# First transfers issued from two engines, one magnitude sum on ScalarE, and the query weights made ternary by two comparisons

**Profile.** One profiled execution on the slowest core, in us unless ns is written; L12 is line 12 of the kernel. 1 busy time (PEld: TensorE's weight loads), 2 busy tenths in 40 slices (PEclk: granted clock), 3 DMA queues, 4 the chain that ended last, 5 costly groups with the idle time before them and its releaser, 6 DMA issues.

```text
span 179.7 us, 4327 instructions; the slowest of 8 cores (176.8 to 179.7 us)
## 1 busy us (share of the span) xinstructions
PE 170.3 (95%) x1540; PEld 149.2 (83%) x1540; DVE 143.4 (80%) x413; ACT 86.7 (48%) x216; POOL 62.3 (35%) x95
## 2 busy tenths in 40 slices
PE   7998996799899999999999999999999999999994
PEld 7997994598788988988989888889898877897784
DVE  0788976978999898999898989897876986835472
ACT  2298799636756355565153244233442525232240
POOL 5003459939882323340161246143321331101000
PEclk9999999659999999999999999999999999999999
DMA  5899996000000000000000000000000000000000
GB/s 173 162 300 305 297 329 208 10 0 4 0 5 0 0 2 4 0 0 4 4 2 2 4 0 0 4 0 0 5 0 0 0 0 4 0 4 2 0 0 29
DMA packets 4116, 8.36 MB, mean 47 GB/s; under 512 B 512, under 2 KB 1920, under 8 KB 3840
## 3 DMA queue, kind: packets, MB, share of 16 engines
q1 hardware_dynamic: 4096, 8.10, 15.2%
HBM read 7.96 MB, written 0.13 MB: 45 GB/s over the span
## 4 chain that ended last, share of the span: by engine, by line
PE 76%; DMA 5%; DVE 4%; SPq 4%; ACT 4%; issue 4%; POOL 1%; DVEq 0%; POOLq 0%; ACTq 0%
PE EX L1091 26%; PE KB L1160 7%; DMA wk_n<-in_wk 5%; PE EX L937 4%; PE TT L1137 3%; PE TT L957 3%; PE GB L1213 3%; PE TT L1013 3%; PE GB L898 2%; PE S L853 2%; PE TT L946 2%; SPq L278 2%; PE TT L981 2%; PE TT L1029 1%; PE TT L1102 1%
## 5 line engine op out<-in xcount | busy, mean ns | idle before, releaser
L1654 DVE SCALAR_TENSOR_TENSOR wout_f<-hb,gates,wout_f 128x256 f32<-128x256 f32 x56 | 28.0, 501 | 2.7 <-issue 0.3
L610 ACT ACTIVATE hb<-EX 128x512 f32<-128x512 f32 x35 | 20.4, 594 | 17.9 <-PE EX L1091 17.0
L1091 PE MATMUL EX<-we_hi,x_hi 128*128 128x512 f32 x68 | 22.2, 408 | 0.0
L1091 PE MATMUL EX<-we_lo,x_hi 128*128 128x512 f32 x68 | 21.4, 395 | 0.0
L1091 PE MATMUL EX<-we_hi,x_lo 128*128 128x512 f32 x68 | 21.3, 395 | 0.0
L1091 PEld LDWEIGHTS EX<-we_hi,x_lo 128*128 128x128 f32 x68 | 12.8, 188 | 3.1
L1091 PEld LDWEIGHTS EX<-we_lo,x_hi 128*128 128x128 f32 x68 | 12.8, 188 | 3.0
L341 POOL TENSOR_TENSOR rs_f<-mv_f,mhalf 128x1 f32<-128x1 f32 x9 | 5.0, 551 | 23.9 <-DVE mv_f L1565 23.9
L1091 PEld LDWEIGHTS EX<-we_hi,x_hi 128*128 128x128 f32 x68 | 11.2, 189 | 1.1
L337 POOL TENSOR_TENSOR r2m<-u,mhalf 128x1 f32<-128x1 f32 x8 | 5.6, 703 | 18.5 <-DVE u L1518 18.5
L840 PE MATMUL S<-ones 128*128 128x128 f32 x72 | 11.0, 320 | 1.0 <-POOL mhalf L294 1.0
(11 more groups left out here) (316 smaller groups left out, 491.5 us busy)
## 6 DMA issues: line engine op xcount, KB each, us to landing
we_f<-in_wexp SPq DMA_DIRECT2D x2, 1024.0 KB, 13.2
wqkv_f<-in_wqkv SPq DMA_DIRECT2D x2, 384.0 KB, 3.7
rw<-in_rows SPq DMA_DIRECT2D x1, 644.0 KB, 16.3
xs<-in_x SPq DMA_DIRECT2D x1, 640.0 KB, 9.7
sbd<-in_wlast SPq DMA_DIRECT2D x2, 256.0 KB, 7.1
kT<-in_wlast SPq DMA_DIRECT2D x2, 256.0 KB, 8.7
c<-in_cst SPq DMA_DIRECT2D x1, 266.5 KB, 6.6
xs<-in_x SPq DMA_DIRECT2D x1, 256.0 KB, 7.2
```

Source lines behind the costliest of these rows:

```text
L610: act.activation(hb[:, g, :], EX[:, g % 2, :], ACT.Gelu_apprx_tanh).then_inc(f_gelu, 1)
L1091: last = pe.matmul(EX[:, g % 2, :], h[:, P * k:P * k + P], w[:, k, group(g)], start=(k == 0 and i == 0), stop=(k == KH - 1 and i == 2))
L1654: dve.scalar_tensor_tensor(out=acc[:, e % 2, :], in0=h, scalar=gates[:, e:e + 1], in1=acc[:, (e + 1) % 2, :], op0=ALU.mult, op1=ALU.add).t ...
```

**Starting point.**

| | us |
|---|---|
| runs | 180.8, 181.91, 182.25; median 181.91 |
| the profiled execution, its time | 181.53 |
| its span on the slowest core (core 3) | 179.7 |
| spans of the other seven cores | 176.8 to 177.8 |
| busy in the span: TensorE, VectorE | 170.3, 143.4 |
| busy in the span: ScalarE, GpSimd | 86.7, 62.3 |

**Reference program.**

```python
def _weight_quant(w):
    scale = 1.0 / jnp.clip(jnp.mean(jnp.abs(w)), 1e-05, None)
    q = jnp.clip(jnp.round(w * scale), -1.0, 1.0) / scale
    return w + jax.lax.stop_gradient(q - w)
...
h = _rmsnorm(x, qkv_norm_w, eps)
qkv = h @ _weight_quant(qkv_w).T
...
x = x + _L0_attn_a_ref(_layernorm(x, axis=-1), ...)
x = x + _L0_ffn_ref(_layernorm(x, axis=-1), ...)
x = x + _L0_attn_b_ref(_layernorm(x, axis=-1), ...)
x = x + _L0_ffn_ref(_layernorm(x, axis=-1), ...)
```

**Change tried.** ScalarE issues six of the transfers (the second half of the first weight matrix, tiles 0 to 2 of the tokens, and the three weights of the fold), SyncE the others, in another order: the second weight matrix now goes ahead of tiles 3 and later. The identity, the small constants and the row of norm weights come as one array, `first`. The magnitudes of the second half are summed by an activation on ScalarE. VectorE centres tile 0 before it computes the mean magnitude, and makes the query weights by comparing them with plus and minus half the mean (two passes, where there were three); the clipping of the key and value weights now stands behind the low part of tile 0. ScalarE turns tile 0 into its high part between the scaling of the keys and that of the values. Ten filling products are left out, and TensorE transposes tile 0 before it sums the magnitudes. The declarations of the new tiles, offsets and semaphores are left out of the diff.

```diff
@@ -264,23 +270,16 @@
 
         @block.sync
         def _(sp):
-            for k in range(KH):
-                sp.dma_start(wqkv_f[:, k, :], wqkv[:, k, :]).then_inc((ld_wqkv0, ld_wqkv1)[k], 16)
-            sp.dma_start(xs[:, 0, :], x_t[:, 0, :]).then_inc(ld_x0, 16)
-            sp.dma_start(ident, cst[:, C_ID:C_ID + P]).then_inc(ld_id, 16)
-            sp.dma_start(sm[:], small).then_inc(ld_sm, 16)
-            sp.dma_start(rw[:, 0:R_B1], rows[:, 0:R_B1].to_broadcast([P, R_B1])).then_inc(ld_norms, 16)
-            sp.dma_start(c[:, C_DIFF:C_END], cst[:, C_DIFF:C_END]).then_inc(ld_c, 16)
-            sp.dma_start(xs[:, 1:3, :], x_t[:, 1:3, :]).then_inc(ld_x1, 16)
+            sp.dma_start(wqkv_f[:, 0, :], wqkv[:, 0, :]).then_inc(ld_wqkv0, 16)
+            sp.dma_start(first[:], small).then_inc(ld_first, 16)
+            sp.dma_start(c[:], cst).then_inc(ld_c, 16)
+            sp.dma_start(wproj_f[:], wproj).then_inc(ld_wproj, 16)
             sp.dma_start(xs[:, 3:NT, :], x_t[:, 3:NT, :]).then_inc(ld_x, 16)
-            sp.dma_start(wproj_f[:], wproj).then_inc(ld_wproj, 16)
-            for to, w in ((bd, bdiag), (wq_n, wq), (wk_n, wk)):
-                sp.dma_start(to[:], w).then_inc(ld_fold, 16)
             for g in range(GROUPS):
                 sp.dma_start(last_row[g], wlast[:, group(g)].to_broadcast([P, 512])).then_inc(ld_last, 16)
             for k in range(KH):
                 sp.dma_start(we_f[:, k, :], wexp[:, k, :]).then_inc((ld_e0, ld_e1)[k], 16)
-            sp.dma_start(rw[:, R_B1:R_END], rows[:, R_B1:R_END].to_broadcast([P, R_END - R_B1])).then_inc(ld_rows, 16)
+            sp.dma_start(rw[:], rows.to_broadcast([P, R_END])).then_inc(ld_rows, 16)
             sp.dma_start(wout_f[:], wout).then_inc(ld_wout, 16)
             sp.dma_start(wv_f[:], wv).then_inc(ld_b, 16)
             sp.dma_start(wo_f[:], wo).then_inc(ld_wo, 16)
@@ -375,7 +374,7 @@
                     product(pair_of(u), kk)
 
             def norm_weights():
-                pool.wait_ge(ld_sm, 16)
+                pool.wait_ge(ld_first, 16)
                 pool.tensor_tensor(norm2[:], sm[:, S_NORM:S_NORM + KH], sm[:, S_PROJN:S_PROJN + KH],
                                    ALU.mult).then_inc(s_norm2, 1)
                 pool.tensor_tensor(wsq[:], sm[:, S_NORM:S_NORM + KH], sm[:, S_NORM:S_NORM + KH],
@@ -481,6 +480,16 @@
 
         @block.scalar
         def _(act):
+            act.dma_start(wqkv_f[:, 1, :], wqkv[:, 1, :]).then_inc(ld_wqkv1, 16)
+            act.dma_start(xs[:, 0, :], x_t[:, 0, :]).then_inc(ld_x0, 16)
+            act.dma_start(xs[:, 1:3, :], x_t[:, 1:3, :]).then_inc(ld_x1, 16)
+            for to, w in ((bd, bdiag), (wq_n, wq), (wk_n, wk)):
+                act.dma_start(to[:], w).then_inc(ld_fold, 16)
+
+            def magnitudes():
+                act.wait_ge(ld_wqkv1, 16)
+                act.activation(tern[:, 1, :], wqkv_f[:, 1, :], ACT.Abs, accum_out=absum[:, 1:2]).then_inc(s_abs1, 1)
+
             def exp_table():
                 act.preload_act_table(ACT.Exp)
 
@@ -490,7 +499,7 @@
 
             def token_decays():
                 act.wait_ge(ld_c, 16)
-                act.wait_ge(ld_sm, 16)
+                act.wait_ge(ld_first, 16)
                 act.activation(lam_k[:], sm[:, S_S:S_S + HEADS], ACT.Exp, scale=c[:, C_REV:C_REV + 1])
                 for k in range(KH):
                     act.activation(lam_q[:, k, :], c[:, C_TT:C_TT + P], ACT.Exp, scale=sm[:, S_DECAY + k:S_DECAY + k + 1])
@@ -519,7 +528,7 @@
                 last.then_inc(s_exp, 1)
 
             def ternary(i):
-                act.wait_ge(s_clipped, i + 1)
+                act.wait_ge(s_clipped, i)
                 if i == 1:
                     act.wait_ge(s_ones, 6)
                 act.activation(wqkv_t[:, :, D * i:D * i + D], tern[:, :, D * i:D * i + D], ACT.Identity,
@@ -674,10 +683,11 @@
             def values_hi():
                 act.wait_ge(ld_b, 16)
                 act.activation(wb_hi[:, :, W_V:W_V + D], wv_f[:], ACT.Copy).then_inc(s_bhi, 1)
+            exp_table()
+            magnitudes()
             scaled_weights(1)
-            exp_table()
+            hi_h(0)
             scaled_weights(2)
-            hi_h(0)
             ternary(1)
             ternary(2)
             token_decays()
@@ -857,7 +867,7 @@
                 if m == 0:
                     pe.wait_ge(s_ones, 1)
                 for i in halves:
-                    pe.wait_ge(s_abs, i + 1)
+                    pe.wait_ge(*((s_abs, 1), (s_abs1, 1), (s_abs, 2))[i])
                     last = pe.matmul((TA, TF)[m][:, 0:1], ones[:], absum[:, i:i + 1], start=(i == halves[0]),
                                      stop=(i == halves[-1]))
                 last.then_inc(s_sum, 1)
@@ -877,7 +887,7 @@
 
             def turn_h(n):
                 if n == 0:
-                    pe.wait_ge(ld_id, 16)
+                    pe.wait_ge(ld_first, 16)
                 since(pe, p_hn, n + 1)
                 since(pe, p_state, p_before(n))
                 for k in range(KH):
@@ -1230,10 +1240,9 @@
             warm_up(4)
             warm_up(6)
             warm_up(6)
+            turn_h(0)
             sum_magnitudes(0)
             warm_up(2)
-            warm_up(10)
-            turn_h(0)
             warm_up(4)
             project(0)
             turn_h(1)
@@ -1427,9 +1436,23 @@
         @block.vector
         def _(dve):
             def magnitudes(i):
-                dve.wait_ge((ld_wqkv0, ld_wqkv1, ld_wproj)[i], 16)
+                dve.wait_ge(ld_wqkv0 if i == 0 else ld_wproj, 16)
                 w = wqkv_f[:, i, :] if i < KH else wproj_f[:].rearrange("p k n -> p (k n)")
                 dve.tensor_reduce(absum[:, i:i + 1], w, AX.X, ALU.add, apply_absolute_value=True).then_inc(s_abs, 1)
+
+            def bounds():
+                count = 3 * D * D
+                dve.wait_ge(s_sum, 1)
+                dve.tensor_scalar(thr[:, 0:1], TA[:, 0:1], -0.5 / count, -0.5e-5, ALU.mult, ALU.min).then_inc(s_thr, 1)
+                dve.tensor_scalar(thr[:, 1:2], TA[:, 0:1], 0.5 / count, 0.5e-5, ALU.mult, ALU.max).then_inc(s_thr, 1)
+
+            def ternary_q():
+                dve.wait_ge(s_thr, 1)
+                dve.tensor_scalar(tern[:, :, 0:D], wqkv_f[:, :, 0:D], thr[:, 0:1], None, ALU.is_lt).then_inc(s_low, 1)
+                dve.wait_ge(s_thr, 2)
+                dve.wait_ge(s_low, 1)
+                dve.scalar_tensor_tensor(out=wqkv_t[:, :, 0:D], in0=wqkv_f[:, :, 0:D], scalar=thr[:, 1:2],
+                                         in1=tern[:, :, 0:D], op0=ALU.is_gt, op1=ALU.subtract).then_inc(s_tern, 1)
 
             def mean_magnitude(m):
                 count = (3, 1)[m] * D * D
@@ -1449,12 +1472,12 @@
                                   ALU.mult, ALU.add).then_inc(s_scaled, 1)
 
             def clipped_weights(i):
-                dve.wait_ge(*((s_scaled, 1), (s_scaled_a, 1), (s_scaled_a, 2), (s_scaled, 2))[i])
+                dve.wait_ge(*((s_scaled_a, 1), (s_scaled_a, 2), (s_scaled, 1))[i - 1])
                 w = part_of(i, tern, tern2)
                 dve.tensor_scalar(w, w, ROUND - 1.0, ROUND + 1.0, ALU.max, ALU.min).then_inc(s_clipped, 1)
 
             def ternary(i):
-                dve.wait_ge(s_clipped, i + 1)
+                dve.wait_ge(s_clipped, i)
                 dve.tensor_scalar(part_of(i, wqkv_t, wproj_t), part_of(i, tern, tern2), ROUND, None,
                                   ALU.subtract).then_inc(s_tern, 1)
 
@@ -1482,11 +1505,11 @@
 
             def centred(n):
                 if n == 0:
-                    dve.wait_ge(ld_norms, 16)
+                    dve.wait_ge(ld_first, 16)
                 since(dve, p_mv, n + 1)
                 since(dve, p_hT, n - 1)
                 dve.scalar_tensor_tensor(out=hn[:, n % 2], in0=xs[:, n, :], scalar=mv_a[:, n, 0:1],
-                                         in1=rw[:, R_QKVN:R_QKVN + D], op0=ALU.subtract, op1=ALU.mult).then_inc(p_hn, 1)
+                                         in1=norm_row, op0=ALU.subtract, op1=ALU.mult).then_inc(p_hn, 1)
 
             def lo_h(n):
                 since(dve, p_hi, n + 1)
@@ -1791,19 +1814,17 @@
                 dve.tensor_tensor(decay[:, 0:8, :], decay[:, 0:8, :], causal.unsqueeze(1).to_broadcast([P, 8, P]),
                                   ALU.mult).then_inc(s_decay0, 1)
             magnitudes(0)
-            magnitudes(1)
             statistics(0)
+            mean_h(0)
+            centred(0)
             mean_magnitude(0)
-            mean_h(0)
-            scaled_weights(0)
-            clipped_weights(0)
-            ternary(0)
-            centred(0)
+            bounds()
+            ternary_q()
+            lo_h(0)
             variances(0, 1)
             value_scales(0, 1, 0)
             clipped_weights(1)
             clipped_weights(2)
-            lo_h(0)
             statistics(1)
             statistics(2)
             mean_h(1)
@@ -2160,7 +2181,6 @@
 def constants(core):
```

(30 more changed lines are left out.)

**Predicted.** TensorE was expected to wait for VectorE, ScalarE and transfers in the first 28 us, then be 95% busy. Landing +2.7, fold wait -1.0 and early gain -0.5 summed to +1.2, giving 183.1 us, range 180.2 to 185.2.

**Outcome.** Run time went up by 2.2%.

| | before | changed |
|---|---|---|
| median, us | 181.36 (179.59 to 182.25) | 185.6 (184.17 to 187.12) |
| ratio | | 1.0224, 95% interval 1.0112 to 1.0335 |
| spans of the cores in the profiled execution | 176.8 to 179.7, median 177.45 | 180.7 to 184.9, median 182.3 |

A forecast was written before the change was run, and what follows sets the result against it.

The forecast's parts named there:

- the opening: The first 28 us, where TensorE waits for VectorE, ScalarE and transfers; a shift there should reach the end almost whole.
- VectorE's wait for that transfer: Statistics of tile 3 need the 640 KB transfer and stand ahead of tile 1's low part, which the second projection needs.
- the same 1.7 us: The second projection was to follow the landing of the 640 KB transfer by 1.7 us, as before.
- a second queue adds no rate: With the DMA engines 98% busy at 316 GB/s before, a second queue was expected to add no rate there.
- I put the landing near 16.8, 2.7 later: The 640 KB transfer, landed at 14.13 before, was to land near 16.8: the +2.7 us term of the sum.
- The 3.3 MB that I counted up to it: The sum moved by the 640 KB transfer's landing, put close to what the old kernel had in at 18.41.
- The 1 us that the slow stretch was to give back: Fewer small packets in the stretch that moved 177 GB/s before might give back 1 us of the landing.
- Minus 1.0 for the wait for the fold weights: After the second projection, the wait of 1.0 us for the fold weights was to go.
- minus 0.5 of the early gain: The first projection was to end about 0.5 us earlier, a gain lost in the wait; counted as -0.5.
- The query products 1 to 1.5 us earlier: In the first projection, two VectorE passes instead of three and one sum on ScalarE were to start them 1 to 1.5 us earlier.

**Why the prediction was wrong: the late tokens landed 4.8 us later and not 2.7, and nothing was given back.**

The forecast was 183.1 us in a range of 180.2 to 185.2, with 0.42 for a time within 1% of before and 0.33 for slower; measured were 185.6, slower by 4.2 us, just outside the range. The main cause is the new transfers. The 640 KB of tokens for tiles 3 and later land at 18.7 us instead of 13.9 (medians of the cores), and VectorE stands idle for them on all eight cores, for 1.4 to 3.3 us, where before it did on three, for 0.3 to 0.9. Their statistics stand in its list ahead of the low part of tile 1, so the second projection (that of tile 1) starts at 20.5 instead of 16.2, and the span of the median core grows by 4.85. With the compute of before and only the new transfers, the kernel took 186.87 us (ratio 1.0332, 1.0251 to 1.0413); with the new compute and the old transfers it took 182.55 (1.0129, 1.0056 to 1.0202).

The landing is late because the three fold weights run beside those tokens on a second queue: with the tokens put ahead of the second weight matrix alone it stayed at 18.4, with the fold weights put behind both as well it was 15.1. But that landing is not all that the new transfers cost. With it at 15.1 the second projection still started at 19.6, and the kernel took 183.82 us (1.0167, 1.0094 to 1.024, which overlaps the 1.0112 to 1.0335 of the changed kernel); with the same compute and all transfers as before it started at 17.3. Between these two runs tile 0 landed at 8.5 and at 7.2, the mean magnitude came at 10.7 and at 9.7, and TensorE's granted clock in 15 to 20 us was low on six cores (0.66 to 0.81) and on two (0.66, 0.68). So a second path, over tile 0, the mean and the first projection, is only 1 us shorter than the wait for the tokens.

- That the opening is where the time is made, and that a shift of it reaches the end: right. The second projection moved by 4.35 and the span of the median core by 4.85.
- That VectorE's wait for that transfer would govern, that the second projection follows it by the same 1.7 us, and that a second queue adds no rate: right. From the start of those statistics to the end of the low part of tile 1 it is 1.67 us on the slowest core of both kernels. The DMA engines were 92% busy or more from 5 us on, and the transfer lost its share. "DMA: Bandwidth & Descriptors" of the Trainium skill, section "Issuing engines are not separate DMA queues", says that transfers from any issuer run on the same 16 engines and interleave, and that several issuers save issue time only. The traces agree: 257, 240 and 310 GB/s in the stretches from 5, 10 and 15 us with two issuers, 177, 316 and 283 with one, and 3.4 MB moved by 15 us with either. Issue time was saved, 2.99 instead of 4.46 for the issue of these tokens, and they landed later all the same.
- "I put the landing near 16.8, 2.7 later": this is the step that failed, the largest term of the sum. It is 4.8 later. The 3.3 MB that I counted up to it had been in at 18.41 in the kernel before, and the changed kernel landed at 18.5 on its slowest core; the row was right and what I took off it was not. The 1 us that the slow stretch was to give back did not come: what 5 to 10 us moved more, 10 to 15 us moved less. Nor does the sum come out: 18.41 less 1 is 17.4, and 14.13 with 1.05 MB more at 316 GB/s, less 1, is 16.4.
- The bytes issued up to a transfer also understate what moves before it lands. On core 3 of before, about 3.1 MB had moved when it landed at 14.13 (180, 177 and 316 GB/s over 5, 5 and 4.1 us), with 2.3 MB issued up to it. On core 0 of the changed kernel it is about 4.5 MB at 18.5 (179, 257, 240 and 310 GB/s over 5, 5, 5 and 3.5 us), with 3.4 MB ahead, beside and in it (my 3.3, in units of the rates). The other 0.8 and 1.1 MB are transfers issued later, by this count.
- "Minus 1.0 for the wait for the fold weights, minus 0.5 of the early gain": neither was there. The wait of 1.0 stood on core 3 only, the slowest of that execution; on the seven others TensorE had no such wait, and their fold started right behind the second projection. I read one core's row as the kernel's. Core 4 of before:

```profile
16.14 0.36 PE L898 MATMUL EX<-wqkv_t,h_hi 128*128 128x256 f32 x1
...
17.65 0.61 PE L873 MATMUL TT<-bd,wq_n 128*128 128x128 f32 x4
```

- "The query products 1 to 1.5 us earlier": they start 1.1 later (13.42 after 12.31). From the mean to them it is 2.3 us instead of 4.0, but the mean comes 2.8 later, at 11.1 instead of 8.3: centring tile 0 ahead put the sum of magnitudes behind the landing of tile 0 on TensorE and on VectorE, and tile 0 lands 1.2 later (8.6 instead of 7.4). This loss is hidden behind the late tokens in the changed kernel: with the sum put first and all else kept, the copy of the first projection came 1.45 earlier and the second projection still started at 19.9. It shows once the transfers are as before, as 1.25 us in the median core's span. Putting the sum first there brought the ratio to 1.0019 (0.9956 to 1.0082), but its trace doesn't confirm by which path.
- The clock of TensorE I had left out. Ahead of the transpose of tile 0 TensorE stands idle (1.67 us on core 0, 2.4 to 3.9 on the others), and in all eight cores the granted clock in 10 to 15 us is 0.50 to 0.68, where it was 1.00. The first projection then runs partly at the lower of the two levels, 1.2 and 2.4 GHz; this was covered by the wait for the tokens. Not covered was a second fall, in 20 to 25 us, behind that wait, in cores 0 and 1: from the second to the third projection they took 4.8 and 4.6 us, the six other cores 3.2. Those two have the longest spans, 184.9 and 184.2 against 180.7 to 182.6, and the slowest core sets the time. The Trainium skill, "TensorE: Matmul & The Clock Gate", section "What's actually happening", has it that "the default state is throttled, and activity releases the throttle"; the falls behind the idle stretches agree with it. How much of the first fall is due to the ten filling products that were left out is open, as no run changes them alone.

**What to carry to other kernels.**

Before you move a transfer to another issuer, ask which landing the compute waits for first, and count against it all that will be in flight with it: on the other queue, and behind it on its own. A transfer that is needed later belongs behind the one that is needed first, whichever engine issues it. When a row of the old kernel has the same bytes in at a certain time, take nothing off that time without a row that shows why. When you take a wait away, look at what stands just behind it: here 3.3 us of landing were worth 0.7 at the next step. And when a list is reordered to do one thing ahead, look at what now stands behind that thing's own input: here a sum that needed nothing of tile 0 came to wait for it.

**What the runs showed of the hardware.**

- A transfer of 640 KB took 9.7 us from issue to landing with the three fold weights behind it (core 3 of before) and 15.5 with them on the second queue (core 0 of the changed kernel); about 0.8 and 1.1 MB issued later moved ahead of its landing. The 256 KB ahead of it on the same queue changed its landing by 0.25 us, within what landings differ between executions, the 768 KB beside it, together with that, by 3.6.
- Tile 0, 128 KB, was issued third on the one queue, at 1.6 us, and landed at 7.4 in the median of the cores (7.2 and 7.9 in two other kernels with the transfers on one queue). Issued second on ScalarE's queue, at 1.15 us, beside SyncE's, it landed at 8.6.
- The longer VectorE waited for the late tokens, the more cores lost TensorE's clock in 20 to 25 us: two of eight in the changed kernel (median wait of the eight cores 2.5 us), six with the sum of magnitudes put first (3.5), seven with the compute of before (3.9). Whether a core falls differs from core to core of one run, and the slowest one is what is measured.
- With the compute of before TensorE is idle for 0.6 us or less directly ahead of the transpose of tile 0 (up to 1.7 us at one point earlier), and under the new transfers the clock in 10 to 15 us stayed at 1.00 in all eight cores; in the changed kernel, idle for 1.7 to 3.9 us there, it fell in all eight. The new compute under the old transfers was idle for 1.5 to 2.8 us there and kept 0.98 to 1.00 in 10 to 15 us; two of its cores fell in 15 to 20. So the length of the gap does not by itself say in which stretch a core falls.
